# A Transformer-XL attention layer and an fp4 feed-forward: the last query block's later stages get code of their own

### Which function is being tuned?

```python
S, C, H, I = 2048, 128, 16, 352          # tokens, width, heads, hidden width
# attention with a relative shift, a head is 8 wide
Q, K, V = heads(x @ Wq), heads(x @ Wk), heads(x @ Wv)
scores = (Q @ K.T + u @ K.T + rel_shift(Q @ r.T + v @ r.T)) / sqrt(8)
att = merge(softmax(scores) @ V) @ Wo + bo
x = layernorm(x + att)

def fp4(x):                              # blocks of 16 along the last axis
    scale = maximum(max(abs(xb)) / 6, 1e-12)
    idx = searchsorted([.25, .75, 1.25, 1.75, 2.5, 3.5, 5.], abs(xb / scale))
    return [0., .5, 1., 1.5, 2., 3., 4., 6.][idx] * sign(xb) * scale

g, u = fp4(x) @ fp4(w_gate).T, fp4(x) @ fp4(w_up).T
x = layernorm(x + fp4(silu(g) * u) @ fp4(w_down).T)
```

### What was edited?

The list `LAST` keeps one entry, the copy of the last four heads' values; each engine gets straight code for the rest of the last block. What prepares the block's extra key term (`shifts`, `ez`, `next`) stands at places 3, 6, 7 and 8 of the slot after the last unit of maxima, while scores still run. The division by the softmax's sum is done for the first twelve heads first and then for the last four. Transposes and products write banks of PSUM of their own, in two halves of two tiles; VectorE reads the products of Wo, gate, up and down from PSUM, where ScalarE copied them out before. The fp4 chain has eight operations with the last multiplication: two pairs are joined by `scalar_tensor_tensor`, and sign times scale is made by GpSimd. Signs are no longer waited for ahead of the block maxima. The last store goes in two halves. The other three blocks' code is as before.

```diff
--- before.py
+++ after.py
@@ -403,6 +403,33 @@
     h_scaled = sem("h_scaled")
     hq_done = sem("hq_done")
     stored = sem("stored")
...
     dve_chain = sem("dve_chain")
     pool_chain = sem("pool_chain")
     v_zero = sem("v_zero")
@@ -457,18 +484,9 @@
     for name, place in W_PLACES.items():
         AT.setdefault(divmod(place, EXTRA + 1), []).append((name, 0))
 
-    order = ["shifts", "ez", "next", "values", "den", "rden", "mean", "mean_T", "wo", "sum1", "stats1", "rstd1",
-             "norm1", "x_parts", "x_scale", "xq_T"]
-    LAST = [(key[:2], NQ - 1) for name in order for key in PLACES
-            if key[0] == name and PLACES[key] >= 0 and len(key) < 3]
-    LAST.insert(len(LAST) - 1, (("xq", 0), NQ - 1))
-    LAST += [((name, y), NQ - 1) for name, y in
-             (("gate", 0), ("up", 0), ("gate", 1), ("hid", 0), ("up", 1), ("gate", 2), ("hid", 1), ("h_parts", 0),
-              ("up", 2), ("h_scale", 0), ("hid", 2), ("gate", 3), ("up", 3), ("hq", 0), ("hid", 3), ("h_parts", 2),
-              ("hq_T", 0), ("hq_T", 1), ("down", 0), ("h_scale", 2), ("down", 1), ("hq", 2),
-              ("sum2", 0), ("stats2", 0), ("sum2", 1), ("stats2", 1), ("hq_T", 2), ("hq_T", 3), ("down", 2),
-              ("down", 3), ("sum2", 2), ("stats2", 2), ("sum2", 3), ("stats2", 3), ("rstd2", 0), ("norm2", 0),
-              ("norm2", 2))]
+    for place, name in ((3, ("shifts", 0)), (6, ("ez", 0)), (7, ("next", 0)), (8, ("next", 2))):
+        AT.setdefault((UNITS, place), []).append((name, NQ - 1))
+    LAST = [(("values", 3), NQ - 1)]
 
 
     BANK_STAGES = ("values", "mean_T", "wo", "xq_T", "gate", "up", "hq_T", "down", "w_T")
@@ -543,6 +561,9 @@
         gate = sb("gate", [128, 2, INNER], F32, att)
         up = sb("up", [128, 2, INNER], F32, att)
         hqT = sb("hqT", [128, 2, 3, 128], F32, att)
+
+        last_t = et[:, 0:TILES, 0:INNER]
+        last_h = et[:, TILES:2 * TILES, 0:INNER]
         x_out = out.rearrange("b (n t p) c -> (b n) p t c", p=128, t=TILES)
 
         def tiles(ap):
@@ -662,8 +683,10 @@
                         load_stack(sp, part_k, part_q, u + STACKS, qst, kst, stack_in[u % STACKS])
                     if (u + 1) % H == 0 and u >= 2 * H - 1:
                         store((u + 1) // H - 2)
-                store(NQ - 1)
-                sp.wait_ge(stored, 16 * NQ)
+                for k in range(2):
+                    sp.wait_ge(last_norm2, k + 1)
+                    sp.dma_start(x_out[NQ - 1][:, 2 * k:2 * k + 2, :], tiles(yo[:, cols(2 * k, 2, C)])).then_inc(stored, 16)
+                sp.wait_ge(stored, 16 * (NQ + 1))
 
             @block.tensor
             def _(pe):
@@ -870,6 +893,51 @@
                 for key, b in LAST:
                     stage(key, b)
 
+
+                for e in range(half_use(UNITS, 0) - SLOTS, half_use(UNITS, 0)):
+                    pe.wait_ge(slot_taken[e % SLOTS], e // SLOTS + 1)
+                for k in range(2):
+                    pe.wait_ge(last_mean, 1)
+                    for y in (2 * k, 2 * k + 1):
+                        ins = pe.transpose(banks[:, k, cols(y % 2, 1, C)], att_sb[:, cols(y, 1, C)], eye32[:])
+                    ins.then_inc(last_meanT, 1)
+                for k in range(2):
+                    pe.wait_ge(last_attT, k + 1)
+                    for y in (2 * k, 2 * k + 1):
+                        ins = pe.matmul(banks[:, 2 + k, cols(y % 2, 1, C)], attT[:, cols(y, 1, C)], wo[:],
+                                        start=True, stop=True)
+                    ins.then_inc(last_wo, 1)
+                for k in range(2):
+                    pe.wait_ge(last_xq, k + 1)
+                    for y in (2 * k, 2 * k + 1):
+                        ins = pe.transpose(banks[:, 4 + k, cols(y % 2, 1, C)], xq[:, cols(y, 1, C)], eye32[:])
+                    ins.then_inc(last_xqT, 1)
+                for y in range(TILES):
+                    pe.wait_ge(last_xqT_kept, y // 2 + 1)
+                    pe.matmul(banks[:, y, 0:INNER], xqT[:, cols(y, 1, C)], wguT[:, 0, 0:INNER],
+                              start=True, stop=True).then_inc(last_gate, 1)
+                    pe.matmul(banks[:, 4 + (y + 2) % TILES, 0:INNER], xqT[:, cols(y, 1, C)], wguT[:, 1, 0:INNER],
+                              start=True, stop=True).then_inc(last_up, 1)
+
+                def turn_hidden(y):
+                    pe.wait_ge(last_hq, y + 1)
+                    for k, (r0, w) in enumerate(CH):
+                        ins = pe.transpose(banks[0:w, y, 128 * k:128 * k + 128], last_h[:, y, r0:r0 + w], eye32[:])
+                    ins.then_inc(last_hqT, 1)
+
+                def down(y):
+                    pe.wait_ge(last_hqT_kept, y + 1)
+                    for k, (r0, w) in enumerate(CH):
+                        ins = pe.matmul(banks[:, 4 + (y + 2) % TILES, 0:C], hqT[0:w, y % 2, k, :], wdT[0:w, k, :],
+                                        start=(k == 0), stop=(k == 2))
+                    ins.then_inc(last_down, 1)
+
+                for y in (0, 2):
+                    turn_hidden(y)
+                    turn_hidden(y + 1)
+                    down(y)
+                    down(y + 1)
+
             @block.scalar
             def _(act):
                 def exps(n):
@@ -974,6 +1042,46 @@
                 for key, b in LAST:
                     stage(key, b)
 
+                for k in range(2):
+                    act.wait_ge(last_meanT, k + 1)
+                    act.copy(attT[:, cols(2 * k, 2, C)], banks[:, k, 0:2 * C]).then_inc(last_attT, 1)
+                for k in range(2):
+                    c = cols(2 * k, 2, C)
+                    act.wait_ge(last_norm1, k + 1)
+                    act.activation(mag[:, 0, c], x1[:, c], ACT.Abs).then_inc(last_xmag, 1)
+                act.activation(sgn[:, 0, 0:TILES * C], x1[:], ACT.Sign).then_inc(last_xsgn, 1)
+                for k in range(2):
+                    act.wait_ge(last_xqT, k + 1)
+                    act.copy(xqT[:, cols(2 * k, 2, C)], banks[:, 4 + k, 0:2 * C]).then_inc(last_xqT_kept, 1)
+
+                def bend(y):
+                    act.wait_ge(last_gate, y + 1)
+                    act.activation(last_t[:, y, :], banks[:, y, 0:INNER], ACT.Tanh, scale=0.5).then_inc(last_tanh, 1)
+
+                def parts(y):
+                    h = cols(y % 2, 1, INNER)
+                    act.wait_ge(last_hid, y + 1)
+                    act.activation(mag[:, y // 2, h], hid[:, cols(y, 1, INNER)], ACT.Abs).then_inc(last_hmag, 1)
+                    act.activation(sgn[:, y // 2, h], hid[:, cols(y, 1, INNER)], ACT.Sign).then_inc(last_hsgn, 1)
+
+                def keep_hidden(y):
+                    act.wait_ge(last_hqT, y + 1)
+                    if y >= 2:
+                        act.wait_ge(last_down, y - 1)
+                    act.copy(hqT[:, y % 2, 0:2, :], banks[:, y, 0:256].rearrange("p (c n) -> p c n", c=2))
+                    act.copy(hqT[0:96, y % 2, 2, :], banks[0:96, y, 256:384]).then_inc(last_hqT_kept, 1)
+
+                bend(0)
+                bend(1)
+                parts(0)
+                parts(1)
+                bend(2)
+                bend(3)
+                parts(2)
+                parts(3)
+                for y in range(TILES):
+                    keep_hidden(y)
+
             @block.vector
             def _(dve):
                 def max_half(u, i):
@@ -1053,14 +1161,111 @@
                             max_extra(u)
                         for key, b in AT.get((u, i), []):
                             stage(key, b)
-                for key, b in LAST:
-                    stage(key, b)
-                    if key in (("mean", 0), ("sum1", 0), ("norm1", 0), ("norm2", 0), ("xq", 0)):
-                        elementwise(dve, (key[0], 0), b, TILES)
-                    elif key[0] in ("hid", "sum2"):
-                        elementwise(dve, key, b, 1)
-                    elif key[0] == "hq":
-                        elementwise(dve, key, b, 2)
+
+                b = NQ - 1
+                for h0, h1 in ((0, H - GROUP), (H - GROUP, H)):
+                    if h0 == 0:
+                        dve.wait_ge(ez_done, NQ)
+                        dve.wait_ge(zv_done, TILES * NQ)
+                        dve.wait_ge(piece_taken, ring[("values", 2), b] + 1)
+                    else:
+                        dve.wait_ge(piece_taken, ring[("values", 3), b] + 1)
+                    link(dve, dve.tensor_tensor(rden[:, :, h0:h1], o_nat[:, b % 2, :, h0:h1, DK],
+                                                ez[:, h0:h1, :].rearrange("p h t -> p t h"), ALU.add))
+                    link(dve, dve.reciprocal(rden[:, :, h0:h1], rden[:, :, h0:h1]))
+                    for y in range(TILES):
+                        ins = dve.tensor_tensor(zv[:, y, h0:h1, :], zv[:, y, h0:h1, :], o_nat[:, b % 2, y, h0:h1, 0:DK],
+                                                ALU.add)
+                    link(dve, ins)
+                    for y in range(TILES):
```

(139 more changed lines are left out.)

### Where does the old version spend its time?

The page is one execution under the profiler, slowest core; times in us unless marked ns, Lnnn a source line. Parts: engine busy times, 40 slices in busy tenths (PEclk is TensorE's granted clock), DMA queues, the critical chain, the costliest instruction groups (busy, mean ns, idle before and its releaser), DMA issues.

```text
span 960.5 us, 51108 instructions
## 1 busy us (share of the span) xinstructions
PE 858.6 (89%) x22497; PEld 686.8 (72%) x22497; DVE 740.4 (77%) x1120; ACT 746.3 (78%) x1452; POOL 411.3 (43%) x686
## 2 busy tenths in 40 slices
PE   4667999999999999999999999999999999999233
PEld 2425989798987775788977866879886856887223
DVE  3449988788988877888979868878888858874366
ACT  3524989898988888888989878889888878889221
POOL 3361862011223536983223737963125548932100
PEclk9767999999999999999999999999999999999665
DMA  9831222121221111111121111121211111210000
GB/s 231 243 95 36 60 51 60 45 60 53 58 55 51 43 50 51 38 47 53 55 63 54 54 51 29 53 54 54 64 53 53 51 31 53 51 31 15 1 1 11
DMA packets 38973, 54.34 MB, mean 57 GB/s; under 512 B 8920, under 2 KB 30360, under 8 KB 38552
## 3 DMA queue, kind: packets, MB, share of 16 engines
q1 hardware_dynamic: 35840, 48.86, 18.0%
q10 hardware_dynamic: 2912, 2.22, 1.0%
HBM read 45.02 MB, written 5.77 MB: 53 GB/s over the span
## 4 chain that ended last, share of the span: by engine, by line
PE 72%; DVE 13%; ACT 5%; issue 4%; DMA 3%; POOL 2%; SPq 1%; POOLq 0%; DVEq 0%; ACTq 0%
PE banks L785 22%; PE banks L746 20%; PE banks L697 10%; PE banks L691 10%; DVE masked_scores L987 3%; DVE mx L992 3%; ACT et L880 2%; PE banks L792 2%; PE banks L823 2%; DMA turn_sb<-turn 2%; PE banks L833 1%; PE banks L766 1%; DVE top L1008 1%; PE banks L756 1%; ACT o_raw L899 1%
## 5 line engine op out<-in xcount | busy, mean ns | idle before, releaser
L880 ACT ACTIVATE et<-banks 128x512 f32<-128x512 f32 x1088 | 635.8, 601 | 64.8 <-PE banks L746 7.2
L746 PE MATMUL banks<-qst,kst 98*32 98x384 bf16 (+3 forms) x4864 | 455.7, 348 | 2.9 <-ACT et L880 2.9
L987 DVE CUSTOM_DVE_ANT_0 masked_scores<-banks,strip 128x1024 bf16<-128x1024 f32 x272 | 332.2, 1222 | 83.6 <-PE banks L697 70.4
L785 PE MATMUL banks<-et,vst 128*32 128x128 f32 x8704 | 371.8, 272 | 11.3 <-ACT o_raw L899 11.0
L992 DVE TENSOR_REDUCE mx<-banks 128x1 f32<-128x1024 f32 x240 | 293.6, 1224 | 58.6 <-PE banks L691 32.8
L785 PEld LDWEIGHTS banks<-et,vst 128*32 128x32 f32 x8704 | 284.9, 109 | 49.0 <-ACT et L880 16.4
L746 PEld LDWEIGHTS banks<-qst,kst 98*32 98x32 bf16 x4864 | 190.9, 96 | 46.8 <-ACT et L880 17.3
L691 PE MATMUL banks<-kst,qst 96*32 96x512 bf16 (+13 forms) x2560 | 206.2, 340 | 14.8 <-DVE mx L987 7.5
L697 PE MATMUL banks<-kst,qst 96*32 96x512 bf16 (+10 forms) x2496 | 206.1, 348 | 3.2 <-DVE mx L992 2.9
L1136 POOL TENSOR_SCALAR_AFFINE_SELECT et<-et 128x512 f32<-128x512 f32 x64 | 40.8, 637 | 285.9 <-ACT et L880 285.1
L691 PEld LDWEIGHTS banks<-kst,qst 96*32 96x32 bf16 x2560 | 93.1, 97 | 38.8 <-DVE mx L987 15.4
(11 more groups left out here) (143 smaller groups left out, 849.9 us busy)
## 6 DMA issues: line engine op xcount, KB each, us to landing
kst<-parts_k SPq DMA_DIRECT2D x128, 96.0 KB
kst<-parts_k SPq DMA_DIRECT2D x128, 64.0 KB
qst<-parts_q SPq DMA_DIRECT2D x128, 48.0 KB
kst<-parts_k SPq DMA_DIRECT2D x128, 32.0 KB
qst<-parts_q SPq DMA_DIRECT2D x128, 32.0 KB
parts_q<-prt SPq DMA_DIRECT2D x21, 128.0 KB, 4.5
turn_sb<-turn SPq DMA_DIRECT2D x8, 256.0 KB, 8.5
qst<-parts_q SPq DMA_DIRECT2D x128, 16.0 KB
```

The lines of the kernel that those rows point to most:

```text
L746: ins = pe.matmul(o[32 * g:32 * g + 32, cols], kst[0:STACK_ROWS, r, v, j], qst[0:STACK_ROWS, r, v, cols], start=(cols.start == 0), stop=(c ...
L785: ins = pe.matmul(pv_bank[32 * x:32 * x + 32, out_cols], vst[:, u % 3, jb, :], et[:, g, 128 * x:128 * x + 128], start=(p == 0), stop=(p == T),
L880: act.activation(et[:, n % ETS, :], piece(m), ACT.Exp, scale=SCALE).then_inc(piece_taken, 1)
L987: dve.tensor_tensor_reduce(out=masked_scores[:, e % SLOTS, :], in0=slot(e), in1=strip[:, at:at + 1024], scale=1.0, scalar=-3.0e38, op0=ALU ...
```

### How long did it take before?

| | before |
|---|---|
| median of 3 runs | 961.03 us (959.8 to 964.41) |
| the profiled execution | 962.23 us, span 960.5 us |
| TensorE matmul busy | 858.6 us, 89% |
| VectorE busy | 740.4 us, 77% |
| ScalarE busy | 746.3 us, 78% |
| GpSimd busy | 411.3 us, 43% |
| share of the chain that ended last | PE 72%, DVE 13%, ACT 5%, issue 4%, DMA 3%, POOL 2% |

### What happened to the run time?

Run time went down by 1.4%.

The changed kernel takes 946.64 us, the median of four runs (945.91 to 948.20), against 960.55 us (959.80 to 964.41, four runs with the one made beside it). The ratio is 0.9856, with a 95% interval of 0.9839 to 0.9873: faster by 13.9 us, or 1.4%.

What follows compares the result with a forecast made beforehand. The prediction took the last 68 us as one serial chain between VectorE and TensorE; gains of 1.7, 4.0, 2.6, 2.4, 5.7 and 0 sum to 16.4 us, giving 945 us, with a range of 941.5 to 949.5.

Steps and rivals of the forecast that it cites:

- The claim that the end is a serial chain: Last 68 us of the span: VectorE and TensorE wait in turn, clock near 0.5; what is removed comes off almost in full.
- The second claim: Last unit, ahead of the end: the operations placed into it cost ScalarE and GpSimd little; no size given.
- The step that failed: fp4 chain: sign times scale moved to GpSimd has several microseconds until VectorE wants it; some 0.7 us off per operation.
- this term of my sum: fp4 chain: moving the product of sign and scale to GpSimd takes 0.7 and twice 0.9 us off, 2.5 us counted.
- up to the gate product: 908.41 to 917.90: joined operations, product on GpSimd and earlier transposes cut 9.5 us to 6.9, a gain of 2.6.
- up to the last transposes: 926.44 to 949.56: two fp4 passes lose three operations each, transposes start after a half; 23.1 to 17.4 us, gain 5.7.
- The rival that I named: fp4 chain and sums: float32 joined operation takes three times the plain 0.89 us, giving back about 18 us; time 963 us.
- Early division: 894.34 to 897.01, softmax's sum and division: twelve heads done ahead leave only small slices; about 1.7 us go.
- Halves and copies up to the block maxima of x: 897.01 to 908.41: halves overlap, two PSUM copies and the wait for signs go; 11.4 to 7.4 us, gain 4.0.
- Gate and up: 917.90 to 926.44: first four products stay (5.0 us); copy, one operation, half of Abs and Sign go; gain 2.4 us.
- Behind the last transposes: Behind 949.56: nothing gained; PSUM sums are read directly, but first norm and second statistics precede GpSimd's second power (1.04 us).

### Why was the prediction right in sign and size, and what it mis-sized?

The forecast was 945 us in a range of 941.5 to 949.5, from a gain of 16.4 us; the kernel takes 946.6 us, 13.9 less than before, and in the profiled executions the stretch that the change touches got 14.6 us shorter. The sum came as near as it did partly by luck: 0.9 us at the end that it didn't have made up for part of the terms that were too large.

**The main cause.** After the last attention product hardly anything overlaps: before the change, 68.3 us of the 960.5 us span went from engine to engine, and the change made this chain 53.7 us long. That covers the whole measured gain. Four things were put back one at a time, each in a run of its own, and the chain's growth was read from one trace each: taking the joined fp4 operations apart gave back 3.2 us, whole instead of halved stages up to the gate product at least 2.8 us, waiting for Sign ahead of the block maxima 1.5 us, copies out of PSUM 1.1 us (in all four runs a lower clock lengthened the stretch at the very end by some 0.4 us, which is taken off). Together that is 8.6 us of 14.6. With the product of sign and scale, 0.3 us, it is 8.9 us; parts put back one at a time need not add up, since one may hide behind another. The rest, 5.7 us, was not undone on the chip and is read from the two traces alone. Of it 1.4 us lie ahead of the transposes of the attention output, and they have two sources: only the slices of four heads are left to divide, and the block's extra key term is ready. In the kernel before, GpSimd was still at it when the last copy of values (`o_nat`) ended at 893.87, and then made the softmax's sum:

```profile
893.08 1.30 POOL L1085 TENSOR_TENSOR shared<-natv,ez 128x256 f32<-128x256 f32 x2 [1.34 <-ACT ez L914]
894.34 0.42 POOL L1092 TENSOR_TENSOR rden<-o_nat,ez 128x64 f32<-128x64 f32 x1
894.79 0.55 DVE L1019 RECIPROCAL rden<-rden 128x64 f32<-128x64 f32 x1 [19.47 <-POOL rden L1092]
```

VectorE began its reciprocal 0.92 us after that copy. In the changed kernel it makes the sum itself 0.03 us after the copy, and is at the reciprocal 0.25 us after it. The other 4.3 us are joined operations and halved last multiplications on the hidden values, powers, statistics, the last normalization and the last store in halves, and clock.

**The claim that the end is a serial chain held.** Every one-source operation that was put back showed in the end in full: two more of them in each of three fp4 passes were expected to cost 2.8 us, and cost 3.2. The clock was not near 0.5 all the way, as I had it: over the stretch it was 0.60 on average before and 0.62 after. A look at the rows with their releasers says it too. In the timeline after:

```profile
899.33 0.60 DVE L1195 TENSOR_SCALAR x<-shared,stats,rstd 128x128 f32<-128x128 f32 x2
...
900.54 0.60 DVE L1195 TENSOR_SCALAR x<-shared,stats,rstd 128x128 f32<-128x128 f32 x2 [0.61 <-POOL rstd L1373]
901.18 0.42 ACT L1051 ACTIVATE mag<-x 128x256 f32<-128x256 f32 x1 [0.79 <-DVE x L1195]
901.63 0.69 DVE L1201 TENSOR_REDUCE top<-mag 128x32 f32<-128x512 f32 x1 [0.48 <-ACT mag L1051]
```

GpSimd releases VectorE, VectorE releases ScalarE, ScalarE releases VectorE, each 0.03 to 0.04 us after the other's end. The second claim, that operations placed into the last unit cost little, held too: the lead of 1.73 us that the changed kernel's trace had at the first masked scores was the same at the last attention copy.

**The step that failed: that GpSimd's product of sign and scale costs the chain nothing because VectorE wants it only some microseconds later.** The first hidden pair, first in the kernel before, then in the changed one:

```profile
928.04 0.19 DVE L1012 TENSOR_SCALAR inv<-inv 128x44 f32<-128x44 f32 x1
```

```profile
916.47 1.38 POOL L1387 TENSOR_TENSOR early<-early,scl 128x704 f32<-128x704 f32 x1 [12.75 <-DVE scl L1202]
916.82 1.07 DVE L1206 TENSOR_SCALAR inv<-inv 128x44 f32<-128x44 f32 x1
```

VectorE did not wait for the result. It waited for the engine. Beside the product, a multiplication of 32 or 44 columns took 0.80, 1.07 and 1.07 us instead of 0.18 and 0.19, and ended each time within 0.05 us of the product: 2.4 us, against three operations of 0.7, 0.9 and 0.9 us that had been moved away. With the product back on VectorE the chain was only 0.3 us longer, and with the product started later on GpSimd, beside the joined operation and the addition, the addition took the loss instead (1.96 us for 0.89) and the chain was 0.4 us longer. So this term of my sum, 2.5 us, was worth 0.3. By stretch: 2.0 us gained up to the gate product for 2.6 forecast, and 4.2 us up to the last transposes for 5.7; the three lost pieces of 0.62, 0.89 and 0.89 us lie in just these stretches and are more than the whole shortfall of 2.1 us there.

The Trainium skill has the rule, in "SBUF — State Buffer", section "Who interferes with whom": VectorE and GpSimd share one pair of ports to SBUF, held for a whole instruction, and whoever comes second fully blocks; VectorE wants it with two inputs in SBUF and in its two-port modes, which `tensor_scalar` can enter. The traces agree: the reciprocal, with one input, began 0.10 us before the product, kept its 0.35 and 0.43 us and did not lengthen it (1.38 us on 704 columns); the `tensor_scalar` and the addition waited; and where the joined operation came first, it kept its 0.89 us and GpSimd's product took 2.02 us for 1.38.

**The rival that I named did not come.** The joined operation could have cost three times a plain one and given the whole gain back; it costs 693 ns on 512 columns and 892 on 704, as the plain two-source operation does (692 and 892 ns before the change). On 352 columns, with one source in PSUM, it takes 518 to 520 ns.

**The sizes of the other terms.** Early division: 1.4 us for 1.7. Halves and copies up to the block maxima of x: 3.6 for 4.0. Gate and up: 2.4 for 2.4. Behind the last transposes I forecast nothing, because the first normalization and the second statistics stand in line ahead of the second power there, and got 0.9. That line does cost 1.05 us: from the last tile's sum to the end of its statistics it is 1.89 us, where it was 0.84. But more came off than it cost. No copy stands between the last product and its sum (0.36 us). A power of two columns takes 0.71 us where one of four took 1.02 (0.32 us with what stands around it). Two normalizations are left behind it instead of four (0.51 us). Only half the rows are left to store behind them: from the last normalization's end to the end of the span it is 2.28 us for 2.78 (0.50 us). The rest, 0.2 us, is mostly clock: the last products found the higher one earlier (2.54 us for 2.70). The rows before, then after:

```profile
951.14 2.70 PE L833 MATMUL banks<-wdT,hqT 128*128 128x128 f32 x12
...
956.60 1.12 DVE L615 TENSOR_SCALAR yo<-y,stats,rstd 128x128 f32<-128x128 f32 x4 [1.52 <-POOL rstd L1098]
```

```profile
935.64 2.54 PE L931 MATMUL banks<-wdT,hqT 128*128 128x128 f32 x12
...
941.32 0.60 DVE L1195 TENSOR_SCALAR yo<-y,stats,rstd 128x128 f32<-128x128 f32 x2 [1.21 <-POOL rstd L1373]
```

### What carries over to other kernels?

In a stretch where each engine waits for the one before it, count instructions and releases, not busy shares: each operation, copy and wait that goes comes off the end nearly in full. Look at the very end too: by the two traces, halves cost 1.05 us there in operations that stand in line and gave back 1.33, because what follows (power, normalization, store) is shorter; no run undid them there. Before a piece is moved from VectorE to GpSimd "beside" VectorE, look at what VectorE does in that time: where it runs two-source operations or plain `tensor_scalar` ones from SBUF to SBUF, the move exchanges one wait for another, and the wait stands in the trace as a long instruction, not as idle time. Two instructions of one kind and size with very different times, one of them ending with another engine's, are the sign of it.

### What did the runs show of the hardware?

- A blocked instruction's wait is inside its busy time: 44 columns took 1.07 us beside GpSimd's product and 0.19 without it, with 0.03 and 0.04 us between it and the instruction before. Sums of busy time count such a wait as work.
- Which instruction is hit depends on who comes first: 1.07 us on the VectorE multiplication in the changed kernel, and 2.02 us for 1.38 on GpSimd's product, with 1.96 for 0.89 on VectorE's addition, when the product came 0.11 us after a joined operation.
- GpSimd's power goes with the columns: 0.71 us for two, 1.04 us for four.
- TensorE's clock during the last six down products was granted at 0.50 (1.2 GHz) throughout in four of the eight kernels, which took 2.93 us for them, and rose to 2.4 GHz before they ended in the other four, the kernel before (2.70 us) and the changed one (2.54) among them, with the same instructions. Differences of 0.4 us in that stretch say nothing about a change. The same holds for the four transposes of the attention output: 1.09 us at 0.50, 0.63 us at 0.93.
